# Local attention in another order: values by tokens, output transposed, projection one slot on, roots as exp of ln

## What was changed

The values are multiplied with the probabilities as the stationary operand, so that the output comes by tokens. It is divided by the row sums there, transposed by TensorE, and projected in the next slot. Square roots with reciprocals become `exp(-0.5 * ln(x))` on ScalarE, with the table sets loaded by hand. The shifted inputs are staged by DMA instead of GpSimd. The order on each engine changes, and PSUM pairs are given out in one fixed ring (`PAIR_USERS`). The projection's residual sum moves with it, and the loop starts one slot later.

```diff
@@ layer norm, ScalarE and VectorE
+    table(k, LN_EXP)                       # preload_act_table_set("natural_log_exp_and_others")
...
-            nc.scalar.activation(k.ln.sd[c], bank(k, 2 * c + 1), ACT.Sqrt, bias=k.eps).then_inc(s.ln_sd, 1)
+            nc.scalar.activation(k.ln.sd[c], bank(k, 2 * c + 1), ACT.Ln, bias=k.eps).then_inc(s.ln_own, 1)
+            act.wait_ge(s.ln_own, a.n * 4 + b * NCH + (c + 1))
+            nc.scalar.activation(k.ln.sd[c], k.ln.sd[c], ACT.Exp, scale=-0.5).then_inc(s.ln_sd, 1)
...
-            nc.vector.reciprocal(k.ln.sd[c], k.ln.sd[c]).then_inc(s.ln_own, 1)
@@ pairs of banks
+PAIR_USERS = ("q", "wo", "k", "v", "tq", "tk", "pv", "s", "f", "ot")
...
-                  q=e, k=e + 2, v=4 - e, tq=6 - e, tk=e, f=e + 2, pv=4 - e, s=e, wo=e + 2, f2=e + 3)
+                  **{name: (e + 2 * n) % 8 for n, name in enumerate(PAIR_USERS)}, f2=e + 3)
...
+def take_pair(pe, k, t, name):             # waits until the pair's last user, four places back, has been read
@@ staging, from GpSimd to SyncE's DMA queue
-    nc.gpsimd.tensor_copy(xs[:, :], k.b.y[:, w.cols.start - 1:w.cols.stop - 1]).then_inc(s.t_xs, 1)
-    nc.gpsimd.tensor_copy(xs[0:64, :], k.b.y[0:64, w.cols]).then_inc(s.t_xs, 1)
+    sp.dma_start(xs[0:64, :], k.b.y[0:64, w.cols]).then_inc(s.t_xs, 16)
+    sp.dma_start(xs[64:128, :], k.b.y[64:128, w.cols.start - 1:w.cols.stop - 1]).then_inc(s.t_xs, 16)
...                                         # f.x in the same way
@@ GpSimd's slot
-            nc.gpsimd.tensor_tensor(pr, pr, wide(k.b.st[:, 32 + 8 * h:40 + 8 * h], 64), ALU.mult).then_inc(s.t_sc, 1)
@@ TensorE's slot, in the new order
+        project("q", 0)
...
+        for a8 in range(PAIRS):            # output projection of the tile before
+            m = nc.tensor.matmul(bank(k, t.wo, cols=128), k.b.wo[:, 128 * a8:128 * a8 + 128],
+                                 k.b.o[:, 128 * a8:128 * a8 + 128], start=(a8 == 0), stop=(a8 == PAIRS - 1))
...                                         # last third of the feed-forward part of the slot before
+        project("k", 1)
+        project("v", 2)
...                                         # transposes of q and k
-                        m = nc.tensor.matmul(
-                            k.ps[64 * r:64 * r + 64, BANK * (t.pv + j) + 32 * a8:BANK * (t.pv + j) + 32 * a8 + 32],
-                            v[rows, 128 * a8 + 64 * r:128 * a8 + 64 * r + 64], pt[rows, r, a8 % 4, c, :],
-                            start=(c == 0), stop=(c == 1))
+        for head in range(2 * PAIRS):
+            a8, r = head // 2, head % 2
...
+            for c in range(2):
+                v = k.b.vp[z.at % 2] if c == 0 else k.b.v[z.at % 4]
+                for j in range(4):
+                    rows = slice(32 * j, 32 * j + 32)
+                    m = nc.tensor.matmul(k.ps[rows, BANK * t.pv + 64 * head:BANK * t.pv + 64 * head + 64],
+                                         pt[rows, r, a8 % 4, c, :], v[rows, 64 * head:64 * head + 64],
+                                         start=(c == 0), stop=(c == 1))
...                                         # scores, then the feed-forward part of this slot
+        for a8 in range(PAIRS):
+            m = nc.tensor.transpose(k.ps[:, BANK * t.ot + 128 * a8:BANK * t.ot + 128 * a8 + 128],
+                                    k.b.ot[:, 128 * a8:128 * a8 + 128], k.m.ident)
+        m.then_inc(s.t_out, 1)
@@ ScalarE's slot
-        nc.scalar.activation(k.b.sd[:, :], k.b.ss[:, :], ACT.Sqrt).then_inc(s.t_copy, 1)
+        nc.scalar.activation(k.b.sd[:, :], k.b.ss[:, :], ACT.Ln, scale=SQUARE_SCALE).then_inc(s.t_copy, 1)
+        nc.scalar.activation(k.b.inv[:, :], k.b.sd[:, :], ACT.Exp, scale=-0.5).then_inc(s.t_copy, 1)
...
-        nc.scalar.copy(k.b.o[:, :].rearrange("p (a j q) -> p j a q", a=PAIRS, j=4),
-                       bank(k, t.pv, 4).rearrange("p (j n) -> p j n", j=4)[:, :, 0:256].rearrange("p j (a q) -> p j a q", q=32)
-                       ).then_inc(s.t_o, 1)
+        nc.scalar.copy(k.b.o[:, :], bank(k, t.ot, 2)).then_inc(s.t_o, 1)
...
+        table(k, GELU)                      # only in part C, and back to LN_EXP in the next slot
@@ VectorE's slot: row sums and their reciprocal move from the end of the slot to the next one's start
-        nc.vector.reciprocal(k.b.inv[:, :], k.b.inv[:, :]).then_inc(s.t_rot, 1)
...
+            nc.vector.tensor_reduce(k.b.st[:, 16 + 8 * h:24 + 8 * h], pr, AX.X, ALU.add).then_inc(s.t_rec, 1)
...
+            nc.vector.transpose(k.b.pt[:, half], k.b.p[:, half]).then_inc(s.t_pt, 1)
...
+        nc.vector.reciprocal(k.b.st[:, 32:48], k.b.st[:, 16:32]).then_inc(s.t_rec, 1)
...                                         # residual sum, cosine(1), rotation of x
+            rec = k.b.st[:, 32 + 8 * h:40 + 8 * h].rearrange("p (r a o) -> p a r o", r=2, o=1).to_broadcast([128, 4, 2, LD])
+            nc.vector.tensor_tensor(out, pv, rec, ALU.mult).then_inc(s.t_scaled, 1)
...                                         # mask and maximum of y, then the division of x by its norms
```

More of the change, by code:

```diff
@@ L308, in hold, with table @@
     eng.sem_inc(k.gates[eng.engine], 1)
+LN_EXP, EXP_TANH, GELU = "natural_log_exp_and_others", "exp_and_others", "gelu_and_others"
+def table(k, name):
+    k.nc.scalar.preload_act_table_set(name)
 def follow(eng, k, after):
@@ L440, in before_slot, with uses @@
     return slot(t.i - 1, t.layer, t.l, t.last)
-def spare_bank_read(eng, k, t):
-    s, p = k.s, before_slot(t)
[L446 to L453, removed]
+def uses(t, name):
+    if name in "qkv":
+        return t.x is not None
+    if name in ("tq", "tk", "s"):
+        return t.y is not None
+    if name in ("pv", "ot"):
+        return t.z is not None
+    if name == "f":
+        return t.group is not None
+    p = before_slot(t)
+    return t.done is not None or p.group is not None or p.kind == "A" and p.before is not None
@@ new lines, in bank_read @@
+def bank_read(eng, k, t, name):
+    s, p = k.s, before_slot(t)
+    if name == "q":
+        need(eng, k, s.t_copy, t.x.n * 7 + 2)
+    elif name == "k":
+        need(eng, k, s.t_copy, t.x.n * 7 + 4)
+    elif name == "v":
+        need(eng, k, s.t_copy, t.x.n * 7 + 5)
+    elif name == "tq":
+        need(eng, k, s.t_heads, t.y.n * 5 + 1)
+    elif name == "tk":
+        need(eng, k, s.t_heads, t.y.n * 5 + 3)
+    elif name == "s":
+        need(eng, k, s.t_max, t.y.n * 4 + 3)
+    elif name == "pv":
+        need(eng, k, s.t_scaled, t.z.n * 2 + 2)
+    elif name == "ot":
+        need(eng, k, s.t_o, t.z.n + 1)
+    elif name == "f":
+        if t.kind == "A":
+            need(eng, k, s.f_act, t.group.n * 7 + 2)
+            if t.i == 8 and not t.last:
+                need(eng, k, s.sc_bc, t.layer + 2)
+        elif t.kind == "B":
+            need(eng, k, s.f_act, t.group.n * 7 + 3)
+        elif t.kind == "C":
+            need(eng, k, s.f_act, t.group.n * 7 + 6)
+        else:
+            need(eng, k, s.f_h, t.group.n * 4 + 3)
+    elif name == "wo":
+        if t.done is not None:
+            need(eng, k, s.t_y, t.n)
+        if p.kind == "A" and p.before is not None:
+            need(eng, k, s.f_y, p.before.n + 1)
+        elif p.kind == "B" and p.group is not None:
+            need(eng, k, s.f_h, p.group.n * 4 + 1)
+        elif p.kind == "C" and p.group is not None:
+            need(eng, k, s.f_act, p.group.n * 7 + 7)
+        elif p.kind == "D" and p.group is not None:
+            need(eng, k, s.f_h, p.group.n * 4 + 4)
@@ L456, in load_scales @@
+def take_pair(pe, k, t, name):
+    at = PAIR_USERS.index(name)
+    for back in (4, 8, 12, 16):
+        n = at - back
+        user = t if n >= 0 else before_slot(t)
+        if user.i >= FIRST_SLOT and uses(user, PAIR_USERS[n % len(PAIR_USERS)]):
+            bank_read(pe, k, user, PAIR_USERS[n % len(PAIR_USERS)])
+            return
 def load_scales(sp, k, index, layer):
@@ L471, in blocks_sync @@
     hold(sp, k, s.pads, a.pads)
+    hold(sp, k, s.ln_done, a.entry.n * 4 + 4)
+    stage_tile(sp, k, slot(FIRST_SLOT - 1, a.m * DEPTH, 0).w)
     all_slots(sp, k, a, sync_slot)
@@ L488, in sync_slot @@
         sp.dma_start(to[0:32, :], last[96:128, :]).then_inc(landed, 16)
-    if t.i == 5 and not t.last:
+    if t.kind == "A" and t.group is not None:
+        need(sp, k, s.t_y, t.n)
+        need(sp, k, s.f_norm, t.group.n * 3)
+        lo = t.group.lo
+        sp.dma_start(k.f.x[0:64, :], k.b.y[0:64, lo:lo + CH]).then_inc(s.f_st, 16)
+        sp.dma_start(k.f.x[64:128, :], k.b.y[64:128, lo - 1:lo - 1 + CH]).then_inc(s.f_st, 16)
+    if t.w is not None:
+        need(sp, k, s.t_proj, t.x.n * 3 + 1)
+        stage_tile(sp, k, t.w)
+    if t.i == 6 and not t.last:
         need(sp, k, s.sc_dg, t.layer + 1)
@@ L551, in pool_slot @@
     nc, s = k.nc, k.s
-    if t.z is not None:
-        need(pool, k, s.t_rec, t.z.n * 3 + 3)
-        for h, pr in enumerate(halves(k.b.p)):
```

(123 more changed lines are left out.)

225 lines of the change are left out of this document (67 added, 158 removed).

## The computation

```python
def local_attention(q, k, v):            # 16 heads of 64, window 32
    ...                                  # each window of 32 queries looks at 64 keys: its own and the last window's
    sim = jnp.einsum('bhwie,bhwje->bhwij', bq, bk2) * 8.0
    sim = jnp.where(mask, -jnp.finfo(sim.dtype).max, sim)
    attn = jax.nn.softmax(sim, -1)
    return jnp.einsum('bhwij,bhwje->bhwie', attn, bv2)

def attn_layer(x, Wqkv, qs, ksc, Wo):
    q, k, v = jnp.split(x @ Wqkv, 3, -1)
    q, k = l2norm(q) * qs, l2norm(k) * ksc    # t / max(|t|, 1e-12) over a head
    q = q * cos * scale + rotate_half(q) * sin * scale
    k = k * cos / scale + rotate_half(k) * sin / scale
    return local_attention(q, k, v).reshape(b, n, 1024) @ Wo

def ffn_layer(x, g, bln, W1, b1, W2, b2):
    xn = (x - mu) / jnp.sqrt(var + 1e-05) * g + bln
    a, gate = jnp.split(xn @ W1 + b1, 2, -1)
    return a * jax.nn.gelu(gate, approximate=False) @ W2 + b2

for i in range(6):
    x = attn_layer(shift_tokens(x), ...) + x
    x = ffn_layer(shift_tokens(x), ...) + x
```

## Where the time went without the edit

| | |
|---|---|
| time, median of 3 runs | 9113.79 us (9100.87 to 9116.95) |
| profiled execution: its time, its span | 9105.22 us, 9103.4 us |
| mean granted TensorE clock | 0.765 |
| TensorE matmul busy | 7004.0 us (77%) |
| VectorE busy | 5273.5 us (58%) |
| ScalarE busy | 3497.1 us (38%) |
| GpSimd busy | 2960.1 us (33%) |
| chain that ended last | PE 40%, DVE 7%, issue 7%, ACT 7%, DMA 1%, POOL 1% |

### Profiler output for the unedited kernel

The page is one execution under the profiler, slowest core; times in us unless marked ns, Lnnn a source line. Parts: engine busy times, 40 slices in busy tenths (PEclk is TensorE's granted clock), DMA queues, the critical chain, the costliest instruction groups (busy, mean ns, idle before and its releaser), DMA issues.

```text
span 9103.4 us, 232053 instructions
## 1 busy us (share of the span) xinstructions
PE 7004.0 (77%) x98208; PEld 4314.5 (47%) x98208; DVE 5273.5 (58%) x6596; ACT 3497.1 (38%) x4729; POOL 2960.1 (33%) x2408
## 2 busy tenths in 40 slices
PE   7868888888886657887888888667766688887876
PEld 2235555555553215555555555455544344444434
DVE  7967777777774447777777777232223254344541
ACT  6845555555553005555555555100001122332221
POOL 0046565665652226665656555000000000000000
PEclk8878888888887768888888888555556777777776
DMA  0011110110100000101111010000000000000001
GB/s 14 1 35 30 31 33 28 33 35 29 35 28 25 0 18 25 35 28 35 33 28 35 26 33 28 5 0 0 0 0 20 31 1 1 1 0 0 0 10 41
DMA packets 46817, 180.46 MB, mean 20 GB/s; under 512 B 9744, under 2 KB 10000, under 8 KB 43536
## 3 DMA queue, kind: packets, MB, share of 16 engines
q1 hardware_dynamic: 45840, 166.30, 5.9%
HBM read 64.56 MB, written 1.05 MB: 7 GB/s over the span
## 4 chain that ended last, share of the span: by engine, by line
PE 40%; DVE 7%; issue 7%; ACT 7%; DMA 1%; POOL 1%; DVEq 0%; ACTq 0%; POOLq 0%; SPq 0%
PE ps L716 4%; PE ps L1359 4%; PE ps L1642 3%; PE ps L750 3%; PE ps L1672 3%; PE ps L629 2%; PE ps L664 2%; ACT b_sq L776 2%; PE ps L1691 1%; PE ps L2027 1%; PE ps L742 1%; PE ps L2057 1%; DVE g_rec L1454 1%; PE ps L1309 1%; ACT b_kt L785 1%
## 5 line engine op out<-in xcount | busy, mean ns | idle before, releaser
L580 POOL TENSOR_TENSOR b_sp<-b_raw,b_tab 128x512 f32<-128x512 f32 x768 | 1421.3, 1882 | 159.7 <-ACT b_raw L774 119.7
L716 PE MATMUL ps<-b_pt,b_v 32*64 32x32 f32 x24576 | 698.9, 247 | 180.1 <-issue 179.7
L716 PE MATMUL ps<-b_pt,b_vp 32*64 32x32 f32 x24576 | 685.2, 254 | 186.3 <-issue 185.2
L888 DVE TENSOR_TENSOR b_a<-b_raw,b_tab 128x1024 f32<-128x1024 f32 x384 | 583.6, 1520 | 370.9 <-ACT b_raw L774 370.6
L716 PEld LDWEIGHTS ps<-b_pt,b_vp 32*64 32x64 f32 x24576 | 628.5, 158 | 345.9 <-issue 344.1
L555 POOL TENSOR_TENSOR b_p<-b_p,b_st 128x512 f32<-128x512 f32 x384 | 418.2, 1110 | 1074.9 <-DVE b_st L949 977.9
L988 POOL COPY g_ws<-g_w 128x384 f32 x16 | 8.1, 509 | 2285.6 <-DVE resid L1473 2284.1
L716 PEld LDWEIGHTS ps<-b_pt,b_v 32*64 32x64 f32 x24576 | 650.8, 165 | 181.4 <-issue 181.0
L1733 ACT ACTIVATE g_pr<-ps 128x512 f32<-128x512 f32 x704 | 366.6, 601 | 838.5 <-PE ps L1672 770.6
L664 PE MATMUL ps<-b_kt,b_qt 64*32 64x64 f32 x24576 | 320.2, 243 | 440.6 <-ACT b_kt L788 366.5
L774 ACT COPY b_raw<-ps 128x1024 f32<-128x1024 f32 x384 | 389.8, 1015 | 638.2 <-PE ps L629 636.5
(11 more groups left out here) (335 smaller groups left out, 14740.8 us busy)
## 6 DMA issues: line engine op xcount, KB each, us to landing
b_vp<-b_v SPq DMA_DIRECT2D x192, 384.0 KB, 3.5
b_vp<-b_v SPq DMA_DIRECT2D x192, 128.0 KB, 3.4
m_w<-in_wexp SPq DMA_DIRECT2D x32, 578.0 KB, 4.5
b_wqkv<-in_watt SPq DMA_DIRECT2D x12, 1536.0 KB, 6.8
b_wf<-in_wffn SPq DMA_DIRECT2D x12, 537.5 KB, 4.3
b_wo<-in_watt SPq DMA_DIRECT2D x12, 512.0 KB, 4.6
b_rot<-in_rot SPq DMA_DIRECT2D x2, 1024.0 KB, 5.1
c_gather<-in_gather SPq DMA_DIRECT2D x1, 2048.0 KB, 10.6
```

Source lines behind the costliest of these rows:

```text
L580: m = nc.gpsimd.tensor_tensor(out[:, :, c, :], raw[:, :, 1 - c, :], sin, ALU.mult)
L716: m = nc.tensor.matmul(k.ps[64 * r:64 * r + 64, BANK * (t.pv + j) + 32 * a8:BANK * (t.pv + j) + 32 * a8 + 32], v[rows, 128 * a8 + 64 * r:1 ...
L888: nc.vector.tensor_tensor(out, src, cos, ALU.mult).then_inc(s.t_cos, 1)
```

## On the chip

Run time went up by 1.3%.

The changed kernel took 9231.22 us (median of 4 runs, 9224.85 to 9238.47) against 9110.76 us of the kernel before in the same comparison: 1.0133 times the time, 95% interval 1.012 to 1.0145. It is 120 us slower; forecast were 8640 us, with 8420 to 8880 as the range. The profiled execution took 9232.05 us, with a span of 9230.2 us. One of the ten executions of the last experiment's kernel took 13150.48 us at a granted clock of 0.448; it is left out of that kernel's ratio, and without it its median is 9137.83 us instead of 9139.38.

What follows compares the result with a forecast made beforehand. TensorE's work of about 20.5 us a local attention slot was taken as the new floor, with slots of 22.0 us. 9114 - 385 (loop) - 98 (outside) gave about 8630 us; predicted 8640 us, range 8420 to 8880.

Steps and rivals of the forecast that it cites:

- outside the loop: Norm chunks trade a 3.35 us reciprocal for an exponential near 0.65 us: 88 us, plus some 10 from the recurrence's norms.
- table loads, divisions, the copy before the projection: Local attention slot: two table loads of 1.28 us, two divisions of 1.1 us and an output copy leave the hand-over ring.
- With some 1.5 us of waiting left, a slot takes 22.0 us.: Local attention loop: TensorE's waiting falls from about 4.5 us a slot, saving 2.0 us in each of 192 slots, 385 us.
- TensorE's work of 20.5 us a slot: Local attention loop: TensorE, busy 19.5 us a slot before, needs about 20.5 us at clock 0.82, the new floor.
- the values and the transposes on TensorE: Local attention slot: 256 value records cost the same 3.9 us; eight transposes of the output add 1.0 us.
- The other side as forecast: Four array tiles in flight instead of eight: values 7 to 8 us, slots 25 us, time 9200 us; chance of slower 0.07.

Runs made afterwards that it cites:

- the last experiment's kernel: Changed kernel with VectorE's division of x by its norms moved up, before the multiplication of the values' output: 9139.38 us, 1.0024 times the kernel before.

## Afterwards

### Why the prediction was wrong

**Main cause.** The slots of the local attention, one for each tile of 128 tokens, became 1.55 us longer (23.52 to 25.07 us in the first of the two blocks, 1.4 us in the second, 192 slots in all). TensorE executes the values and the scores as short matmuls with a weight load each. 256 such instructions last 1.6 to 2.0 us, but the next 16384-byte block of instructions comes 3.1 us or more after the last one, so TensorE stands still. These standstills grew from 2.16 to 3.85 us a slot when the values and scores were put back to back, and TensorE's work from 19.44 to 19.86 us; its other idle time fell by 0.6 us. The change also put this stretch, 9.8 us instead of 7.3, on a loop through VectorE: it now waits for the values (2.8 us a slot) and again for the scores (2.4 us). With half as many matmuls of as many columns in all, which leaves out the odd heads' probabilities, the kernel took 8581 us: standstills 2.8 us a slot less, the slot 3.3 us less. With as many matmuls of half the columns it took 9332 us, but there the scores ran mostly at half clock, which is worth some 100 us by estimate.

**Confirmed: outside the loop.** Exponentials for reciprocals and fewer table loads were sized at 98 us, 88 of them in the eight layer norms between the blocks. A pair of norm chunks went from 17.0 to 10.2 us, and the eight norms together from 276 to 170 us, somewhat more than forecast. The parts outside the two local attention blocks, with six of the eight norms, went from 4348.7 to 4252.8 us, 96 us.

**Confirmed as removals, not as gains: table loads, divisions, the copy before the projection.** The prediction took ScalarE's table loads, GpSimd's divisions of the probabilities and the copy of the output off the path. They went: ScalarE's busy time a slot fell from 12.9 to 10.8 us and GpSimd's from 14.4 to 10.0 us, and TensorE's 2.0 us a slot of waiting for the copy of k is gone. Yet where that wait stood, ahead of the scores, the wait without a releaser grew from 0.7 to 1.8 us a slot. And VectorE's wait for the copy of q, 1.6 us a slot before, is 1.8 us now. The removals freed engines that were 54 and 60% busy.

**The step that failed: "With some 1.5 us of waiting left, a slot takes 22.0 us."** TensorE's work of 20.5 us a slot came near (19.86 measured), in part by luck: it was reckoned at a granted clock of 0.82, and the stretch from 1400 to 1840 us ran at 0.92. The output projection, for one, took 2.0 us a slot instead of 2.5, which made up for the values and transposes below. The wait was wrong. All 4.5 us of TensorE's waiting in the kernel before were taken for hand-overs, which the change could shorten. Half of it, 2.16 us, was standstills for instructions, shown by "issue" (no releaser in the profile) in the middle of a run of matmuls that depend on nothing new. Removing dependencies did not shorten those, and they became 3.85 us. TensorE idled 5.4 us a slot instead of 1.5.

**Mis-sized: the values and the transposes on TensorE.** The values were to stay at 3.9 us and took 4.5, at the higher clock; the transposes were put at 1.0 us and took 1.37. Leaving seven of eight transposes out gave back only 0.49 us a slot for 1.2 us of work (9162 us), so TensorE's work did not count in full either.

**The other side as forecast.** Slower was to come from four tiles of the array in flight instead of eight, with values of 7 to 8 us a slot and a time of 9200 us. The time was near, but the values took 4.5 us, so that was luck for the most part. The effect is there and smaller: at full clock the values' records start 14.2 ns apart in place of 11.2, which is 0.8 us a slot, an estimate from 256 records. With the columns halved the values' work fell to 3.0 us and the kernel got no faster, even with the 100 us of the lower clock taken off, so in this kernel it was mostly hidden behind the standstills. With half as many matmuls it is not: there the values take 4.2 us a slot in the new order and 2.1 in the old one, and the old order's kernel took 8495 us against 8581.

**What each part is worth.** No single one gives the 1.55 us back. From 25.07 us a slot, the projection to v inside the values gave 0.41 us (standstills down by 1.5), the transposes 0.49, VectorE's division moved into its wait for the values 0.63 us in the profiled execution and 0.48 by the median (9139 us), and GpSimd staging in place of DMA 0.03. With the first two together TensorE's work and standstills were those of the kernel before and the slot was still 1.05 us longer (24.57 us). So the standstills are the largest term that grew, +1.7 us, and the loop through VectorE seems to decide how much of it is felt. How the 1.55 us divide between the two is not settled; they overlap, and taking one away uncovers the other.

By the Trainium skill, page "Runtime: NRT & Kernel Launch", section "Instruction fetch mechanics", an engine's instructions are refilled in blocks of 16 KiB, 256 instructions, through a DMA queue of its own, and the cost of crossing a block is mostly hidden. The size agrees with this trace (16384 bytes, stops 128 pairs apart). The hiding does not in these runs of short matmuls: where a crossing stopped TensorE, 2.3 times a slot, it cost 1.6 us in the median, and here the measurement decides.

### What to carry to other kernels

Read "issue" in the middle of a run of small matmuls as instruction supply: count the instructions of the run, and set the time that 256 of them take against the spacing of the instruction blocks in the trace. Where that is the limit, fewer and wider matmuls pay, even at the same columns (9231 to 8581 us here), and narrower ones (9332 us) or fewer copies on other engines did not. Ask of a hand-over that you remove whether a standstill can take its place. Before two bursts are put side by side, or an operation is moved to an engine behind them, ask which engine must then wait through both: here VectorE, which had waited 0.4 us a slot for TensorE, came to wait 5.

### What the runs showed of the hardware

The pace of short matmuls, each with its weight load, depended on tile, columns and clock. At full clock records started 11.2 ns apart with 32x64 tiles and 32 columns moved (values before) and 12.1 ns with 64 columns. With 32x32 tiles it was 8.8, 14.2 and 27.1 ns for 32, 64 and 128 columns, and at half clock 14.2 became 26.5. In the changed kernel 128 pairs of the values lasted 2.0 us; then the engine stopped until a block of 16384 bytes had landed and 1.4 us more had passed. The smallest distance between two blocks was 3.24 us before and 3.06 us after, so a long run of such pairs is supplied at half to two thirds of the rate at which it can execute. The staging transfers, 84,240 packets on the data queue against 45,840, changed neither the standstills (3.81 us a slot against 3.85) nor the time (9225 us with GpSimd staging against 9231 us).
